# Last bias loaded as one row and added by a product with ones; last tile summed by left and right columns

**Trace summary.** The page is one execution under the profiler, slowest core; times in us unless marked ns, Lnnn a source line. Parts: engine busy times, 40 slices in busy tenths (PEclk is TensorE's granted clock), DMA queues, the critical chain, the costliest instruction groups (busy, mean ns, idle before and its releaser), DMA issues.

```text
span 353.7 us, 6852 instructions
## 1 busy us (share of the span) xinstructions
PE 336.4 (95%) x2751; PEld 265.0 (75%) x2751; DVE 206.9 (58%) x781; ACT 163.5 (46%) x199; POOL 13.8 (4%) x26
## 2 busy tenths in 40 slices
PE   8888998899999999999999999999999999999993
PEld 4665675647757967867886788678877888888882
DVE  3425695984967557527904770377016999461965
ACT  1444879888689786476644664100000233220200
POOL 8000000000000000000000300000000000000000
PEclk9999999999999999999999999999999999999998
DMA  7999999999999969897996897001100112210110
GB/s 269 412 381 410 410 408 409 409 409 409 408 402 394 411 243 334 326 336 246 393 295 223 313 309 213 1 2 38 23 2 3 59 61 106 74 40 22 48 45 31
DMA packets 30192, 82.46 MB, mean 233 GB/s; under 512 B 9056, under 2 KB 9712, under 8 KB 30160
## 3 DMA queue, kind: packets, MB, share of 16 engines
q1 hardware_dynamic: 27792, 73.74, 56.6%
q0 software_dynamic: 2368, 8.28, 6.3%
HBM read 76.24 MB, written 4.19 MB: 227 GB/s over the span
## 4 chain that ended last, share of the span: by engine, by line
PE 71%; DMA 23%; ACT 4%; DVE 1%; SPq 1%; issue 0%
PE work L766 37%; DMA arena<-adjT_dram 13%; PE acc L766 10%; DMA mask<-adjT_dram 10%; PE L L821 7%; PE L L766 6%; ACT mask L255 3%; PE T L766 2%; PE S L766 2%; PE S L750 2%; PE T L821 2%; PE T L759 1%; ACT x1T L260 1%; DVE x1T L451 0%; SPq L184 0%; PE L L798 0%
## 5 line engine op out<-in xcount | busy, mean ns | idle before, releaser
L766 PE MATMUL work<-yhl,mask 128*128 128x256 f16 x1312 | 147.3, 273 | 0.2
L766 PEld LDWEIGHTS work<-yhl,mask 128*128 128x128 fp8e4 x1312 | 128.1, 98 | 18.0 <-DVE mask L481 0.7
L255 ACT ACTIVATE mask<-arena 128x1024 fp8e4<-128x1024 int32 x95 | 99.2, 1056 | 52.4 <-DMA arena<-adjT_dram 52.4
L467 DVE SCALAR_TENSOR_TENSOR yhl<-L,yhl 128x256 f16<-128x256 f32 x24 | 10.2, 423 | 61.8 <-ACT yhl L266 61.7
L766 PE MATMUL acc<-yhl,mask 128*128 128x256 f16 x384 | 44.4, 273 | 0.0
L766 PEld LDWEIGHTS acc<-yhl,mask 128*128 128x128 fp8e4 x384 | 37.1, 98 | 6.5 <-issue 2.1
L255 ACT ACTIVATE mask<-mask 128x1024 fp8e4<-128x1024 int32 x33 | 34.6, 1056 | 11.3 <-DMA mask<-adjT_dram 11.2
L821 PE MATMUL L<-w_hi,x1T 128*128 128x512 f16 x96 | 31.2, 380 | 2.6 <-DVE x1T L451 2.6
L266 ACT ACTIVATE yhl<-L 128x256 f16<-128x256 f32 x24 | 9.0, 378 | 50.0 <-PE L L821 49.9
L303 ACT ACTIVATE mask<-mask,shift,rstd 128x256 f32<-128x256 f32 x20 | 10.4, 589 | 32.6 <-DVE shift L650 32.6
L750 PE MATMUL S<-mask,xs 128*32 128x512 fp8e4 x256 | 18.9, 382 | 4.0 <-ACT mask L255 3.8
(11 more groups left out here) (146 smaller groups left out, 330.3 us busy)
## 6 DMA issues: line engine op xcount, KB each, us to landing
arena<-adjT_dram SPq DMA_DIRECT2D x95, 512.0 KB, 7.3
mask<-adjT_dram SPq DMA_DIRECT2D x33, 512.0 KB, 8.8
mask<-xtile_dram POOLq DMA_DIRECT2D x7, 512.0 KB, 7.6
mask<-xT_dram POOLq DMA_DIRECT2D x6, 512.0 KB, 19.7
out_dram<-mask SPq DMA_DIRECT2D x10, 256.0 KB, 2.0
mask<-xtile_dram SPq DMA_DIRECT2D x1, 512.0 KB, 3.5
mask<-wc_dram POOLq DMA_DIRECT2D x1, 512.0 KB, 14.4
out_dram<-spare SPq DMA_DIRECT2D x2, 256.0 KB, 2.0
```

The costliest lines, as they stand in the source:

```text
L255: nc.scalar.activation(mask8[:, o:o + CT * IW], stage[slot_of(n)], ACT.Sign, saturate=False).then_inc(S["mask_ready"], 1)
L467: nc.vector.scalar_tensor_tensor(out=yhl[:, (2 * t + 1) * D:(2 * t + 2) * D], in0=L1_BANK[k][:, D:2 * D], scalar=Y_DOWN, in1=yhl[:, 2 * t ...
L766: last = mm(dst, mask8[:, o:o + P], yhl[:, (2 * j + part) * D:(2 * j + part + 1) * D], start=(clear and part == 0), stop=(stop and part == ...
```

**Starting point.**

| what | before |
|---|---|
| median time | 356.52 us |
| the profiled execution's own time | 355.53 us |
| its span | 353.7 us |
| TensorE busy | 336.4 us (95%) |
| VectorE busy | 206.9 us (58%) |
| ScalarE busy | 163.5 us (46%) |
| chain that ended last | PE 71%, DMA 23%, ACT 4%, DVE 1% |
| DMA moved | 82.46 MB |

**Reference program.**

```python
# N = 4096 rows, D = 256 features; adj is a 0/1 matrix of 4096 x 4096 int32
s = adj @ x[:, 0]                                # layer 0
x = layernorm(x + relu(x @ w_self.T + s[:, None] * w_neigh.sum(axis=1)[None, :]))
agg = mask @ x / maximum(deg, 1)                 # layer 1, mask = adj > 0
self_f = x @ W_self + b_self
nb_f = agg @ W_nb + b_nb
out = concatenate([self_f, nb_f], -1) @ W_comb + b_comb
x = layernorm(x + relu(out))
```

**Modification.** The row b_comb is loaded as 1 KB onto one partition. `fold_bias` begins with a product of a row of ones (one partition) with it, and adds the four products of before to that in the same PSUM bank; VectorE only scales the result. In the last group the last tile is no longer summed in 24 x 2 products of 256 columns, each part by itself. It is done in two halves of its columns: each product takes the left (then the right) 128 columns of both parts, 256 columns in two pieces, into a bank of its own. VectorE adds the two parts of a half with one instruction each, applies relu and the residual to the half and takes its statistics; one bn_aggr joins the two sets of statistics. The inverse root, the norm and the store of the tile are as before.

```diff
--- before.py
+++ after.py
@@ -139,6 +139,7 @@
         bc_r = in_raw(3 * 2 * DH)
         ones_r = in_raw(P)
         bcs = in_raw(2 * DH * P)
+        bcomb_r = in_raw(D)
         wself, wnb = wn_r, ws_r
 
         def bank(name):
@@ -151,14 +152,16 @@
         L1_BANK = [L4, T, L5, L4]
         TP_BANK = {g: [T, L5 if g else acc0[0]] for g in range(GROUPS)}
         END_BANKS = {GROUPS - 1: work, 0: acc0, 6: [L4, L5], 5: [T, Sb], 4: work, 3: acc0, 2: [L4, L5]}
-        LAST_BANKS = [T, Sb, work[0], work[1]]
+        LAST_BANKS = [T, Sb, work[0]]
+
+        HALF_BANKS = [work[1], T]
 
         def of_tile(banks, k):
             return banks[k // 2][:, (k % 2) * D:(k % 2 + 1) * D]
 
         names = """w0_in xc_in wn_in ident_in raw_in bcomb_in ones_set zeros_set prep xs_ready
             turned xT_taken l0_ready l0_taken wprod_ready wprod_taken wmax_ready wsum_ready wscale_steps
-            wscale_ready wparts_ready bcs_ready bias_steps biasb_ready mask_ready s_ready srow_ready comb_ready
+            wscale_ready wparts_ready bcs_ready biasb_ready half_steps mask_ready s_ready srow_ready comb_ready
             comb_taken ssum_ready scol_ready dmax_ready rdeg_ready nb_scale_ready pre_ready u_ready st_ready mv_ready
             inv_steps rstd_ready x1_ready tp_ready x1hi_ready x1lo_ready x1r_hi x1r_ready l1_ready yhi_ready ylo_ready l1_taken
             row_ready row0_ready own_ready own_moved fin_ready v_ready z_ready st2_ready mv2_ready
@@ -225,7 +228,7 @@
                 pool.dma_start(x_turned[g], xT[g]).then_inc(xT_got[g], 16)
             for dst, src in ((ws_r, wsT), (wb_r, wbT), (wc_r, wc), (bc_r, bcol)):
                 pool.dma_start(dst, src).then_inc(S["raw_in"], 16)
-            pool.dma_start(biasb[:, :], bcomb[0:1, :].broadcast_to((P, D))).then_inc(S["bcomb_in"], 16)
+            pool.dma_start(bcomb_r[0:1, :], bcomb[0:1, :]).then_inc(S["bcomb_in"], 16)
             for g in range(4, GROUPS):
                 pool.dma_start(x_turned[g], xT[g]).then_inc(xT_got[g], 16)
             for g in range(TURNED, EARLY):
@@ -539,10 +542,7 @@
                                                ).then_inc(S["wparts_ready"], 1)
             take_l0(4, 1)
             dve.wait_ge(S["wprod_ready"], 4)
-            dve.wait_ge(S["bcomb_in"], 16)
-            nc.vector.tensor_tensor(biasb[:, :], acc0[1][:, 0:D], biasb[:, :], ALU.add).then_inc(S["bias_steps"], 1)
-            dve.wait_ge(S["bias_steps"], 1)
-            nc.vector.tensor_scalar(biasb[:, :], biasb[:, :], SCALE, None, ALU.mult).then_inc(S["biasb_ready"], 1)
+            nc.vector.tensor_scalar(biasb[:, :], acc0[1][:, 0:D], SCALE, None, ALU.mult).then_inc(S["biasb_ready"], 1)
             dve.wait_ge(S["biasb_ready"], 1)
             dve.wait_ge(S["wscale_steps"], 3)
 
@@ -650,8 +650,35 @@
                 nc.vector.scalar_tensor_tensor(out=shift[n % 2][:, :], in0=mean, scalar=-1.0, in1=rstd2[n % 2][:, :],
                                                op0=ALU.mult, op1=ALU.mult).then_inc(S["shift_ready"], 1)
             n, g = GROUPS - 1, FINAL_ORDER[-1]
+            def end_half(n, g, k, half):
+                a, b = k * D + half * D // 2, k * D + (half + 1) * D // 2
+                own_k, x_k = own_end[g][:, a:b], x1_end[g][:, a:b]
+                scale = nb_scale[:, g * TPG + k:g * TPG + k + 1]
+                dve.wait_ge(S["fin_ready"], 2 * (n - 2) + k + 1 + half)
+                for part in range(2):
+                    if part == 1:
+                        dve.wait_ge(S["half_steps"], 3 * half + 1)
+                    nc.vector.scalar_tensor_tensor(out=own_k, in0=HALF_BANKS[half][:, part * D // 2:(part + 1) * D // 2],
+                                                   scalar=scale, in1=own_k, op0=ALU.mult, op1=ALU.add
+                                                   ).then_inc(S["half_steps"], 1)
+                dve.wait_ge(S["half_steps"], 3 * half + 2)
+                nc.vector.scalar_tensor_tensor(out=x_k, in0=own_k, scalar=0.0, in1=x_k, op0=ALU.max, op1=ALU.add
+                                               ).then_inc(S["half_steps"], 1)
+                dve.wait_ge(S["half_steps"], 3 * half + 3)
+                s = (k - 1 + half) * BN
+                nc.vector.bn_stats(stats[:, s:s + BN], x_k).then_inc(S["st2_ready"], 1)
+
             for k in range(TPG):
-                end_tiles(n, g, [k])
+                if k < TPG - 1:
+                    end_tiles(n, g, [k])
+                else:
+
+                    dve.wait_ge(S["mv2_ready"], TPG * n + k)
+                    end_half(n, g, k, 0)
+                    end_half(n, g, k, 1)
+                    dve.wait_ge(S["st2_ready"], TPG * n + k + 2)
+                    nc.vector.bn_aggr(mv[:, 2 * k:2 * k + 2], stats[:, (k - 1) * BN:(k + 1) * BN]
+                                      ).then_inc(S["mv2_ready"], 1)
                 mean, var = moments_of(k, k + 1)
                 dve.wait_ge(S["mv2_ready"], TPG * n + k + 1)
                 inv_std(var, rstd[:, k:k + 1], 1, 1.0, EPS * SCALE * SCALE, S["rstd2_ready"])
@@ -692,7 +719,7 @@
                     pe.wait_ge(S["xT_taken"], 2 * TURNED)
                 elif n == 14:
 
-                    pe.wait_ge(S["bias_steps"], 1)
+                    pe.wait_ge(S["biasb_ready"], 1)
                 elif n == 15:
 
                     pe.wait_ge(S["l0_taken"], 13)
@@ -732,9 +759,11 @@
             def fold_bias():
                 pe.wait_ge(S["bcs_ready"], 2 * DH)
                 pe.wait_ge(S["wprod_taken"], 3)
+                pe.wait_ge(S["bcomb_in"], 16)
+                mm(acc0[1][:, 0:D], ones_r[0:1, :], bcomb_r[0:1, :], start=True, stop=False)
                 for m in range(2 * DH):
                     last = mm(acc0[1][:, 0:D], bcs[:, m * P:(m + 1) * P], wc_r[:, m * D:(m + 1) * D],
-                              start=(m == 0), stop=(m == 2 * DH - 1))
+                              start=False, stop=(m == 2 * DH - 1))
                 last.then_inc(S["wprod_ready"], 1)
 
             def neighbour_sums(g, first, end):
@@ -957,11 +986,24 @@
                                                  j == JT - 1)
                         last.then_inc(S["fin_ready"], 1)
                 if n == GROUPS - 1:
-                    for k in range(TPG):
+                    for k in range(TPG - 1):
                         if k % 2 == 0:
                             pe.wait_ge(S["v_ready"], TPG * (4 + k // 2))
                         for j in range(first, JT):
                             last = aggregate(LAST_BANKS[k][:, 0:D], g, k, j, j == first, j == JT - 1)
+                        last.then_inc(S["fin_ready"], 1)
+                    k = TPG - 1
+                    for half in range(2):
+                        if half == 1:
+
+                            pe.wait_ge(S["v_ready"], TPG * n + 1)
+                        for j in range(first, JT):
+
+                            o = (g * JT + j) * IW + k * P
+                            parts = yhl[:, 2 * j * D:2 * (j + 1) * D].rearrange("p (s c) -> p s c", s=2)
+                            last = mm(HALF_BANKS[half][:, 0:D], mask8[:, o:o + P],
+                                      parts[:, :, half * D // 2:(half + 1) * D // 2],
+                                      start=(j == first), stop=(j == JT - 1), skip_group_check=True)
                         last.then_inc(S["fin_ready"], 1)
```

**Forecast.** The adjacency stream was taken to bound the kernel to about 94 us, then TensorE to 347.67, then VectorE's close and store. Load 0 to 0.32, bias steps 0, split 0.02 us off 356.52 gave 356.3 us, range 355.3 to 357.3.

**Outcome.** The edit hardly moved the run time (-0.38%).

The changed kernel takes 355.13 us, the median of 19 runs (354.40 to 356.60), against 356.75 us for the kernel before in the same job (355.22 to 360.63). The ratio is 0.9962, with a 95% interval from 0.9947 to 0.9977: 0.38% faster, 1.35 us of 356.5 (0.8 to 1.9).

What follows compares the result with a forecast made beforehand.

Steps and rivals of the forecast that it cites:

- no change beyond 0.5%: Whole kernel: the time stays within 0.5%, chance 0.86; faster by over 0.5% had 0.08, slower 0.06.
- a sum of 0 to 0.34 us: Whole kernel: 0 to 0.34 us off 356.52, up to 0.32 from the load and 0.02 from the split.
- the split of the last tile gains nothing: Tail after TensorE's last product: four half-width steps and gaps take 1.42 us against 1.44, a gain of 0.02.
- reading two column pieces would not slow TensorE: Last tile's products: TensorE ends at 347.67 us as before; at half rate, 5.2 us would double, giving 361.8 us.
- the load is worth 0.32 us of the stream: Adjacency stream before about 94 us: dropping the broadcast's 128 KB at 409 GB/s frees 0.32 us.
- VectorE's and TensorE's new steps at the bias count as 0: Bias at 41 us: one VectorE pass fewer, one small TensorE product more; neither sets the pace before 94 us, so 0.
- what the stream gains reaches the end: From the adjacency stream to the kernel's end: at best all of the load's 0.32 us arrives there.

**Why the prediction was right and where it failed.**

The forecast was 356.3 us, no change beyond 0.5%, from a sum of 0 to 0.34 us. Measured were 355.13 us, 0.38% less [0.23, 0.53]: within 0.5% by the ratio, but the gain is about four times the upper end of the sum, and the median lies 0.17 us under the lower end of the range, 355.3. "No change beyond 0.5%" held because that band was wide; the sum behind it missed the gain.

- **That the split of the last tile gains nothing: right.** The four half-width steps and their gaps were put at 1.42 us against 1.44 for the three full ones; the kernel after shows 1.43, and the products 5.25 us against 5.24. A full sum from PSUM takes 0.48 us and a half one 0.36; the relu sum takes 0.42 and 0.29. Half the width costs more than two thirds of the time. The Trainium skill says in "VectorE: DVE Perf Modes", section "The TRN2 errata — SBUF-src ops pay a fixed extra latency per instruction", that the latency is paid between instructions, so that many small tiles pay it each time. The relu sum, which reads SBUF, agrees: 0.29 us for 128 columns, over half of the 0.42 for 256. With the new tail alone the kernel took 356.34 us, ratio 0.9995 [0.9969, 1.0020].
- **That reading two column pieces would not slow TensorE: right.** 48 products took 5.25 us.
- **That the load is worth 0.32 us of the stream: mis-sized by about three.** The step priced 128 KB at the mean rate of 409 GB/s. While the broadcast ran, the DMA engines were just as busy and moved 313, 279 and 361 GB/s in three us: 0.67 us lost to others, and 0.32 for its own bytes, 0.99 in all. Three more broadcasts of the same row brought the stream down to 223 GB/s for 6 us, and the kernel to 362.43 us; three more loads of the same bytes from 128 different rows left it at 396 GB/s and 357.72 us. It is the single source row. The Trainium skill, "DMA: Bandwidth & Descriptors", section "Issuing engines are not separate DMA queues", says that transfers run on the same 16 engines whichever engine starts them; the rows agree, a load issued by GpSimd slows the stream that SyncE issues.
- **That VectorE's and TensorE's new steps at the bias count as 0: failed.** At their own place they cost: from the layer 0 products ahead of the bias to the step behind it, it is 5.54 us and not 5.15, TensorE's added product taking 0.69. That is 0.39 us to the worse, and it does not show at 65 us, where the changed kernel is 0.17 ahead. What the shorter instruction sequence of VectorE does later was left out. Near 88 us VectorE stood idle for 0.31 us before, and for 0.04 after, between preparing the factors of the rows and applying them. Those two steps lie on the chain of waits of the changed kernel. In the kernel before, the chain is on a load instead, up to the copy near 96 us, and VectorE was ready there only some 0.15 us ahead of it. All three kernels in which VectorE makes one pass over the bias without a wait of its own for the load lack the idle time, one with the broadcast in place among them; the eight others have it, and one satisfied wait added to the changed kernel brought it back (0.32 us).
- **That what the stream gains reaches the end: only in part.** From 50 to 96 us two chains run nearly level: the loads, and TensorE with VectorE. Relieving one leaves the other. With the load alone shrunk the kernel took 356.34 us, ratio 0.9990 [0.9966, 1.0015]; with 128 rows in place of one, 356.07 us, 0.9998 [0.9976, 1.0020]. In the profiles of both, the stream's gain is there at 65 us, where the same step starts 1.0 us earlier, and gone at 78, behind a load that landed at 74.7 us as before. Why that load was not earlier stays open. At 155 us there is a second meeting with the loads, where kernels lost between 0 and 2.6 us in their profiles.

**The main cause of the gain is the bias part**: the 1 KB row in place of the broadcast, TensorE's product and VectorE's single pass. The last tile gives 0.01 us. Three kernels have the bias part: the whole change at 0.9962, the bias part alone at 0.9983, and the whole change with one more wait at 0.9981. Weighed by their intervals they come to 0.9970, give or take 0.0011 (an estimate from these three). Nor is it TensorE's clock: among the executions with a mean granted clock of 0.996 or more, these three kernels average 355.06 us (23 of 42), the kernel before 356.19 (32 of 81) and the one with the new tail alone 356.28 (5 of 12). That choice of executions was made afterwards.

In the profiles the first layer 1 products of group 2 start at 95.67 us and not at 96.52, and this 0.85 of the 0.9 us of span is then carried through TensorE's nearly gapless work to the end (0.90 where a run of 96 of its final products starts, 283.89 against 284.79). Of it, 0.31 was there by 78 us already, 0.27 is the vanished idle time of VectorE, and 0.27 comes where a load no longer holds up a copy. These are two single profiles: two kernels with the same instructions up to there, before and with the new tail alone, start at 96.52 and 96.17. The five profiles in which the single-row broadcast is gone start group 2 at 95.78 us on average (95.67, 95.12, 95.55, 96.24, 96.31), the four with the one broadcast at 96.67 (96.52, 96.17, 97.23, and 96.76 with TensorE's clock at its lower level for a while).

How the time divides between the load and VectorE's sequence is not settled. The mean ratios are 0.9995 for kernels with neither changed in effect (before, with the new tail alone, and the change with the broadcast kept beside it), 0.9986 with the load shrunk and the idle time in place (the load alone, and the change with one more wait), 0.9982 with the short sequence and the broadcast in place, and 0.9973 with both (0.9962 for the whole change, 0.9983 for the bias part alone). That would fit two effects of about 0.1% each; the kernel with 128 rows in place of one, 0.9998, in which the stream moves 408 GB/s too but carries the 128 KB, speaks for less from the load. But every interval is 0.15 to 0.27% to a side, and no run tells 0.9962 from 0.998. So part of the 0.38% may be chance. Why reads of one row are slow, and what in VectorE's sequence makes the idle time, was not tried.

**What to carry to other kernels.**

A broadcast to 128 partitions from one DRAM row is not priced by its bytes: look at the GB/s of the us in which it lands, and where the loads are the limit, load a row once and spread it on the chip, or let DRAM hold the copies; the second kept the stream at 408 GB/s here but gave no time that could be measured (0.9998). Before counting a repaired stream as time, look for the chain that runs level with it, and follow the first products of each group through both traces. They show where a gain arises and where it is lost, but a single profile is no measure of its size: two of the same instructions lay 0.35 us apart at 96 us. Splitting a step to overlap it pays only if the fixed part of the instructions is small beside the width that it hides; at 256 columns it was not here (0.42 us whole, 0.29 us for a half).

**What the runs showed that was not expected.**

- Reads of one 1 KB row for 128 partitions brought the whole stream from 409 to 223 GB/s with four such loads in a row, at a DMA share of 0.97: the engines look busy and move little over half.
- Which instructions stand at the bias in VectorE's sequence makes or hides 0.27 us of idle time at one place near 88 us, some 45 us behind them.
- TensorE's granted clock: in the changed kernel with the broadcast kept, after 1.82 us of idle time it fell to 0.50, the lower level of 1.2 GHz, at 21 us, and came back to 1.00 near 24.5; the kernels before and after were idle for 1.72 and 1.80 us there and kept 1.00, and the one with three more loads of 128 rows kept it after 1.95 us. So the length of that one idle time does not tell which of them falls. With three more broadcasts, after 3.00 us of idle time it was 0.50 from 33 to 38 us. So a late load can cost more than its wait.
